# Cross-attention and ternary feed-forward block: four row maxima of |h| over 512 columns become two over 1024

### What does this kernel compute?

```python
# x: (32, 128, 512); weights of the feed-forward half: gate and val (2048, 512), out (512, 2048)
def bit_linear(x, w, b):
    gamma_x = jnp.clip(jnp.max(jnp.abs(x), axis=-1, keepdims=True), 1e-05, None)
    scale_x = 127.0 / gamma_x
    x_dq = jnp.clip(jnp.round(x * scale_x), -128.0, 127.0) / scale_x
    ...                                   # w_dq: w rounded to -1, 0, 1 times gamma_w
    return jnp.einsum('bsd,hd->bsh', x_ste, w_ste) + b

x = x + xattn(layernorm(x), ctx_512, ctx_512, Wc, bc)
n = layernorm(x)
gate = jax.nn.silu(bit_linear(n, gate_w, gate_b))
val = bit_linear(n, val_w, val_b)
x = x + bit_linear(gate * val, out_w, out_b)      # max |gate * val| over each row of 2048
```

### Which lines change?

`peak` reads two chunks at once and is called twice per tile. The first call waits for the second product and stands where the calls for chunks 0 and 1 stood; the second one waits for the fourth product and stands behind `x_peak`, where the call for chunk 3 stood. `h_peak` reduces two numbers per row instead of four. In the straight part ahead of the first step the calls stand likewise.

```diff
-        peak_c = sb("peak_c", [P, 2, CH])
+        peak_c = sb("peak_c", [P, 2, CH // 2])
...
             def peak(t, c):
                 if t.there():
-                    dve.wait_ge(h_ready, t.n * 4 + c + 1)
-                    dve.tensor_reduce(peak_c[:, t.half, c:c + 1], h[:, t.half, c, :], AX.X, ALU.max, apply_absolute_value=True).then_inc(peak_ready, 1)
+                    dve.wait_ge(h_ready, t.n * 4 + 2 * c + 2)
+                    dve.tensor_reduce(peak_c[:, t.half, c:c + 1], h[:, t.half, 2 * c:2 * c + 2, :], AX.XY, ALU.max, apply_absolute_value=True).then_inc(peak_ready, 1)
 
             def h_peak(t):
                 if t.there():
-                    dve.wait_ge(peak_ready, t.n * 4 + 4)
+                    dve.wait_ge(peak_ready, t.n * 2 + 2)
...
                 ln2_variance(t.ahead(3))
                 add_bias(t.ahead(1), 2)
                 peak(t.ahead(1), 0)
-                peak(t.ahead(1), 1)
                 add_bias(t.ahead(1), 3)
                 ln2_apply(t.ahead(3))
-                peak(t.ahead(1), 2)
                 x_peak(t.ahead(3))
-                peak(t.ahead(1), 3)
+                peak(t.ahead(1), 1)
                 x_unit(t.ahead(3))
                 h_peak(t.ahead(1))
                 x_scale(t.ahead(3))
...
             straight(0, 1, lambda t: add_bias(t, 1))
+            straight(0, 1, lambda t: add_bias(t, 2))
             straight(0, 1, lambda t: peak(t, 0))
-            straight(0, 1, lambda t: add_bias(t, 2))
+            straight(0, 1, lambda t: add_bias(t, 3))
+            straight(2, 3, ln2_apply)
             straight(0, 1, lambda t: peak(t, 1))
-            straight(0, 1, lambda t: add_bias(t, 3))
-            straight(0, 1, lambda t: peak(t, 2))
-            straight(2, 3, ln2_apply)
-            straight(0, 1, lambda t: peak(t, 3))
             straight(2, 3, x_peak)
```

### What did one profiled run look like?

How to read it: one execution, slowest core, us unless ns; L and a number is a source line. 1 busy time by engine, 2 the same in 40 slices (tenths; PEclk the granted TensorE clock), 3 DMA queues, 4 the chain that set the end, 5 groups by cost and what they waited for, 6 DMA issues and landing times. The chain is left out here.

```text
span 810.2 us, 17499 instructions
## 1 busy us (share of the span) xinstructions
PE 732.8 (90%) x4722; PEld 416.0 (51%) x4722; DVE 729.4 (90%) x1546; ACT 566.4 (70%) x1626; POOL 519.7 (64%) x492
## 2 busy tenths in 40 slices
PE   4999999999887888888878999999999999999996
PEld 2665555565554545454543544554555455445543
DVE  4999999999999999999968999999999999999983
ACT  4787777877667676666865866776677668667753
POOL 2766666666455555555526777877777787778773
PEclk9999999999899999999988999999999999999998
DMA  6233333333223232321300000000000000000000
GB/s 220 79 118 104 90 102 112 117 111 87 95 78 98 75 100 61 106 73 63 139 27 1 27 27 13 26 26 26 13 26 26 26 13 26 26 17 21 27 27 26
DMA packets 45673, 50.12 MB, mean 62 GB/s; under 512 B 3664, under 2 KB 28240, under 8 KB 45392
## 3 DMA queue, kind: packets, MB, share of 16 engines
q1 hardware_dynamic: 44832, 48.25, 18.7%
q10 hardware_dynamic: 816, 1.57, 0.6%
HBM read 41.42 MB, written 8.39 MB: 61 GB/s over the span
## 5 line engine op out<-in xcount | busy, mean ns | idle before, releaser
L714 PE MATMUL bank<-w_up,v_side 128*128 128x512 bf16 x1024 | 233.6, 381 | 4.8 <-DVE pT L970 4.7
L429 ACT ACTIVATE probs<-bank,bias 128x128 f32<-128x128 f32 x512 | 182.1, 375 | 69.4 <-DVE bias L806 68.4
L321 POOL TENSOR_TENSOR probs<-probs,rden 128x512 f32<-128x512 f32 x128 | 143.1, 1119 | 85.8 <-DVE rden L813 85.8
L369 POOL TENSOR_TENSOR probs<-pT,w_in 128x512 f32<-128x512 f32 x128 | 167.1, 1315 | 47.7 <-ACT pT L501 47.6
L714 PEld LDWEIGHTS bank<-w_up,v_side 128*128 128x128 bf16 x1024 | 98.9, 98 | 119.7 <-DVE pT L970 4.2
L506 ACT ACTIVATE probs<-probs,quant_h 128x1024 f32<-128x1024 f32 x64 | 70.1, 1141 | 104.1 <-DVE quant_h L995 104.1
L574 PE MATMUL bank<-b_up 128*128 128x512 f32 x256 | 133.7, 615 | 6.8 <-DVE gamma L862 3.2
L731 PE MATMUL bank<-w_down,hT 128*128 128x512 bf16 x512 | 117.8, 384 | 0.2 <-ACT hT L513 0.2
L429 ACT ACTIVATION_READ_ACCUMULATOR probs<-bank,bias 128x1 f32 x512 | 109.1, 213 | 0.0
L979 DVE TENSOR_REDUCE peak_c<-probs 128x1 f32<-128x512 f32 x128 | 87.0, 680 | 24.3 <-POOL probs L369 24.3
L420 ACT ACTIVATE pT<-bank 128x512 f32<-128x512 f32 x128 | 73.1, 603 | 40.6 <-PE bank L584 40.5
(11 more groups left out here) (84 smaller groups left out, 1141.0 us busy)
## 6 DMA issues: line engine op xcount, KB each, us to landing
X<-in_x SPq DMA_DIRECT2D x32, 256.0 KB, 2.7
w_in<-in_L_ffn_gate_w SPq DMA_DIRECT2D x32, 256.0 KB, 2.6
w_in<-in_L_ffn_val_w SPq DMA_DIRECT2D x32, 256.0 KB, 2.9
w_in<-in_L_ffn_out_w SPq DMA_DIRECT2D x32, 256.0 KB, 3.6
out<-y_out SPq DMA_DIRECT2D x32, 256.0 KB, 2.0
k_side<-in_ctx SPq DMA_DIRECT2D x32, 64.0 KB, 2.3
v_side<-in_ctx SPq DMA_DIRECT2D x32, 64.0 KB, 2.4
X<-in_L_xattn_Wc ACTq DMA_DIRECT2D x1, 1024.0 KB, 7.0
```

Source lines behind the costliest of these rows:

```text
L321: pool.tensor_tensor(p, p, r, ALU.mult).then_inc(p_ready, 1)
L369: pool.tensor_tensor(h[:, t.half, c, :], gate[:, c, :], val[:, c, :], ALU.mult).then_inc(h_ready, 1)
L429: last = act.activation(probs[:, t.half, hd, g * P:(g + 1) * P], S[hd][:, g * P:(g + 1) * P], ACT.Exp, bias=bias[:, t.half, c:c + 1], scal ...
L714: last = pe.matmul(B[c % 2][:], xqT[:, t.half, k * P:(k + 1) * P], w_up[:, m, k, c * 512:(c + 1) * 512], start=(k == 0), stop=(k == KD - 1))
```

### What were the times without the change?

| what | us |
|---|---|
| median of three runs | 810.39 |
| lowest, highest run | 808.13, 810.74 |
| span of the profiled execution | 810.2 |
| busy: PE, DVE | 732.8, 729.4 |
| busy: ACT, POOL | 566.4, 519.7 |

### What was expected?

A ring through ScalarE, GpSimd and VectorE, not one engine's load, was taken to bound the step; 0.53 + 0.17 = 0.70 us per tile over 32 tiles, 22 us, takes 810.4 to 832.5 us, range 825 to 837.

### Did it help?

The edit cost 2.9% of the run time.

| what | before | after |
|---|---|---|
| median, us | 810.53 (4 runs) | 833.29 (4 runs) |
| lowest, highest run | 808.13, 810.74 | 832.07, 834.33 |
| span of the profiled execution | 810.2 | 830.9 |
| DVE busy | 729.4 | 719.7 |
| one feed-forward step | 11.71 | 12.48 |

The changed kernel takes 1.0292 times as long, with a 95% interval of 1.0273 to 1.0311. VectorE works 9.7 us less and the kernel takes 22.8 us more.

The account below looks back on a forecast made before the run.

Parts of the forecast that it names:

- the ring: Feed-forward step: waits from quant_h through ScalarE's list, GpSimd's last products and VectorE's last maximum set 11.71 us, not one engine's load.
- The late maximum: VectorE's last maximum, behind the fourth product, reads 1024 columns instead of 512: about 0.53 us more per tile.
- The early maximum: VectorE's maximum behind the second product, 0.53 us longer, delays the fourth add_bias pair and the fourth product: some 0.17 us per tile.
- The sum: Both terms over the feed-forward half: 0.53 + 0.17 = 0.70 us per tile, 32 tiles, 22 us slower.
- The way to the other side: VectorE's load sets the step: two saved fixed costs give 0.16 us per tile, about 805 us; faster had chance 0.03.

### Why was the prediction right, and which terms were off?

The kernel became slower because both wider maxima lie on the ring that sets the feed-forward step, and VectorE's idle time, from which they would have to be paid, lies in front of them, while it waits for their last input. (The ring: quant_h releases ScalarE's rounding of h; ScalarE's list leads on to the third silu, that to GpSimd's last two products, these to VectorE's last maximum, and that to the next quant_h.) The step, from one rounding to the next, went from 11.71 to 12.48 us. With the late pair (chunks 2 and 3) alone merged it was 12.09 us, with the early pair (chunks 0 and 1) alone 12.10, so the halves cost 0.38 and 0.39 us.

- **What bounds the step.** The prediction took this ring of waits through ScalarE, GpSimd and VectorE, and not an engine's load, as the limit. This held. VectorE's busy time fell by 9.7 us while the kernel took 22.8 us more, and TensorE, busy 99.5% of the time from 600 to 780 us by the profile of the kernel before, did not hold the step at 11.71 us when a small VectorE operation on the ring became shorter because GpSimd's addition of bo was left out (11.56 us).
- **The late maximum.** Forecast: 512 more columns behind the fourth product, 0.53 us per step. The duration was right: 1220 ns against 680. The term measured 0.38 us, since the forecast left the small operations behind the maximum at the length they had. One of them, `step_x` (the two scales of the next tile, 128x2), stood still in the kernel before until GpSimd's addition of bo to x was over (352 ns); behind a longer maximum it comes after that addition and takes 209. With that addition left out of the kernel before, `step_x` took 209 ns and the kernel 804.14 us against 809.44; with the last maximum of the changed kernel cut to 512 columns it took 356 ns again, and the step 12.10 us.
- **The early maximum.** Forecast: it starts when the second product ends, as before, and pushes the last `add_bias` pair and with it the fourth product, by 0.17 us. The way was right and the size was not: 0.39 us. The `add_bias` pair ended where forecast (8.97 us after the rounding). But in the kernel before the fourth product had started earlier than assumed, at 8.72 us and not at half of the pair of products (8.82), as the second of that pair takes 1.46 us and the first about 1.24; that is 0.10 us. And after the change it starts 0.14 us after `add_bias` ends (629.41 to 629.55), a way between engines for which the sum had no term. The fourth silu, which now waits for the first operation of the same pair, ends 0.01 us later (629.42), and the profile names it as what the product waited for; which of the two came last stays open.
- **The sum.** 0.70 us per step was forecast and 0.77 measured; the errors of the two terms, -0.15 and +0.22 us, nearly cancel, and 833.29 us lies close to the 832.5 that were forecast partly for that reason. (32 steps of 0.70 us are 22.4 us, which the forecast put at 22.) In the profiled pair 31 steps of 0.77 us make 24 us, of which 20.7 are left in the spans, and that helped as well. About 1.0 us of the rest is at the start: the first two steps of the kernel before took 12.48 and 11.96 us. Another 1.9 is at the end: behind the start of the last `add_bias` for chunk 3 the kernel takes 18.8 us before and 16.9 after. There the last down projection took 5.71 us in one and 4.13 in the other, at mean granted clocks of 0.66 from 797 to 807 us and of 0.81 from 819 to 828; both fell to the lower of the clock's two levels (0.50, 1.2 GHz) for a part of that time, after TensorE had waited 3.20 and 4.61 us. The one-sided variants and the kernel without the addition of bo, with waits of 3.2 to 3.7 us, took 4.70 to 5.70 us there, so this is not put down to the change.
- **The way to the other side.** If VectorE's load had set the step, fewer instructions would have made the kernel faster, to about 805 us. VectorE did get lighter; but its wait in front of the maxima grew, from 18.7 to 40.6 us in the 280 us from 500 to 780.

On the stall of `step_x`, the Trainium skill ("SBUF — State Buffer", section "Who interferes with whom") says that VectorE's `tensor_scalar` can take a port pair that it shares with GpSimd, and that whoever comes second is held until the first is done. The traces agree that it is held: 352 ns beside GpSimd's addition, 209 without. They show less than a full wait by the recorded spans, though: `step_x` started at 609.35 and ended at 609.70, 0.03 us after the end of GpSimd's span, and not a whole 0.21 us after it. Whether the pair was free before that end, or a part of `step_x` passed while it was held, the runs do not tell.

### What carries over to other kernels?

Before merging operations of a fixed list, ask of each part when its input is there: a part that could be done during a wait, and is merged into one that waits for the last input, adds its columns to the path, while the merge saves only a fixed cost (here about 0.08 us against 0.53, of which 0.38 and 0.39 were left to see in the step). Idle time ahead of an operation can hide only what is ready in it; in the kernel before the maximum over the first chunk stood in that time, and the merge took it out. And measure a step from one fixed event on the ring, here the rounding, in both kernels: the differences then fall apart into terms that single runs can test.

### What did the runs show of the hardware that was not expected?

- A VectorE `tensor_scalar` on 128x2 numbers took 209 ns alone and 352 to 357 when GpSimd's 128x512 addition was under way; with that addition left out, the 0.14 us per step were worth 0.6% of this kernel. One on 128x1 numbers (`x_unit`, 609.09) was not held: it took 144 ns beside the addition and 144 with the addition left out.
- The traces show the same between larger operations, which no run changed alone: `ln2_apply` (128x512) took 0.67 us when issued while a GpSimd product ran, and 0.54 when GpSimd was idle; a product that started while `ln2_apply` ran took 1.45 us instead of 1.27.
